# A Strassen linear layer in split f32: first product A12 B21, loads in that order, identity added by VectorE

**Profiler page.** The page is one execution under the profiler, slowest core; times in us unless marked ns, Lnnn a source line. Parts: engine busy times, 40 slices in busy tenths (PEclk is TensorE's granted clock), DMA queues, the critical chain, the costliest instruction groups (busy, mean ns, idle before and its releaser), DMA issues.

```text
span 188.0 us, 2287 instructions
## 1 busy us (share of the span) xinstructions
PE 177.2 (94%) x849; PEld 139.9 (74%) x849; DVE 117.3 (62%) x152; ACT 74.8 (40%) x99; POOL 21.5 (11%) x27
## 2 busy tenths in 40 slices
PE   7899999199999999999999999999999999999990
PEld 5687687058888887888888868868888887788870
DVE  4499799979999599960338219389690276420014
ACT  4269464014345858626312364141320745225000
POOL 1057132821012000000003020000000000000000
PEclk9999999969999999999999999999999999999999
DMA  5999994071002034583916930041000000503305
GB/s 123 314 398 382 386 380 144 28 251 59 0 0 112 0 75 154 200 242 132 243 76 216 209 136 0 0 165 63 0 0 0 3 0 11 214 0 115 112 0 223
DMA packets 12779, 24.28 MB, mean 129 GB/s; under 512 B 1760, under 2 KB 1760, under 8 KB 12768
## 3 DMA queue, kind: packets, MB, share of 16 engines
q1 hardware_dynamic: 11808, 20.98, 33.2%
q0 software_dynamic: 960, 3.15, 4.8%
HBM read 15.74 MB, written 8.39 MB: 128 GB/s over the span
## 4 chain that ended last, share of the span: by engine, by line
PE 74%; SPq 7%; DMA 6%; issue 4%; DVE 3%; ACT 3%; POOL 1%; DVEq 0%; ACTq 0%
PE g L727 13%; PE g L723 13%; PE g L719 12%; PE h L719 10%; PE h L723 10%; PE h L727 10%; DMA w_raw<-w 6%; PE h L771 4%; SPq L211 4%; ACT fa L363 3%; SPq L208 3%; PE h L778 2%; PE g L778 1%; DVE fa L595 1%; DVE fb L607 1%
## 5 line engine op out<-in xcount | busy, mean ns | idle before, releaser
L330 ACT ACTIVATE x_hi<-x_sb 128x1024 fp32r<-128x1024 f32 (+1 forms) x32 | 30.5, 952 | 52.8 <-PE g L719 17.2
L719 PE MATMUL g<-x_hi,w_hi 128*128 128x512 f32 x96 | 29.6, 401 | 0.6 <-DVE w_hi L630 0.6
L727 PE MATMUL g<-x_hi,w_lo 128*128 128x512 f32 x96 | 29.2, 396 | 0.0
L503 DVE TENSOR_TENSOR x_lo<-x_sb,x_hi 128x1024 fp32r<-128x1024 f32 (+1 forms) x20 | 20.1, 1005 | 14.4 <-ACT x_hi L330 14.4
L503 DVE TENSOR_TENSOR x_over<-x_sb,x_hi 128x1024 fp32r<-128x1024 f32 x12 | 14.7, 1224 | 15.7 <-ACT x_hi L330 15.6
L719 PEld LDWEIGHTS g<-x_hi,w_hi 128*128 128x128 f32 x96 | 18.4, 193 | 4.9 <-ACT x_hi L330 1.0
L719 PE MATMUL h<-x_hi,w_hi 128*128 128x512 f32 x64 | 21.7, 400 | 0.0
L727 PEld LDWEIGHTS g<-x_hi,w_lo 128*128 128x128 f32 x96 | 18.6, 194 | 4.0
L363 ACT ACTIVATE fa<-g,bias_sb 128x512 f32<-128x512 f32 x24 | 15.6, 687 | 13.8 <-PE g L778 8.8
L723 PE MATMUL h<-x_lo,w_hi 128*128 128x512 f32 x64 | 21.1, 390 | 0.0
L727 PE MATMUL h<-x_hi,w_lo 128*128 128x512 f32 x64 | 21.0, 389 | 0.0
(11 more groups left out here) (63 smaller groups left out, 230.3 us busy)
## 6 DMA issues: line engine op xcount, KB each, us to landing
x_sb<-x SPq DMA_DIRECT2D x32, 256.0 KB, 5.4
out<-fa SPq DMA_DIRECT2D x24, 256.0 KB, 2.4
w_raw<-w SPq DMA_DIRECT2D x16, 256.0 KB, 6.9
out<-fb SPq DMA_DIRECT2D x8, 256.0 KB, 2.9
a_raw<-lora_a,a_at POOLq DMA_INDIRECT x8, 4.6
b_raw<-lora_b,b_at POOLq DMA_INDIRECT x4, 6.1
idx_sb<-idx SPq DMA_DIRECT2D x1, 4.0 KB, 3.2
bias_sb<-bias SPq DMA_DIRECT2D x1, 4.0 KB, 3.2
```

The costliest lines, as they stand in the source:

```text
L330: nc.scalar.activation(x_high(s, p, k), x_source(p, k), ACT.Copy).then_inc(x_hi_done[p], 1)
L503: nc.vector.tensor_tensor(x_low(s, p, k), x_source(p, k), x_high(s, p, k).bitcast(F32), ALU.subtract).then_inc(x_lo_done[p], 1)
L719: return nc.tensor.matmul(bank[j][:], w_high(p, k)[:, j * P:(j + 1) * P], x_high(s, p, k), start=start, stop=False, skip_group_check=p in ...
L727: return nc.tensor.matmul(bank[j][:], w_low(p, k)[:, j * P:(j + 1) * P], x_high(s, p, k), start=False, stop=(k == HALF - 1), skip_group_ch ...
```

**Old kernel.**

| | before |
|---|---|
| time, median of 3 runs (lowest to highest) | 189.62 us (188.29 to 190.48) |
| profiled execution: its own time, its span | 189.78 us, 188.0 us |
| TensorE matmul busy | 177.2 us (94%) |
| VectorE busy | 117.3 us (62%) |
| ScalarE busy | 74.8 us (40%) |
| GpSimd busy | 21.5 us (11%) |
| share of TensorE in the chain that ended last | 74% |

**Task.**

```python
base_out = jnp.einsum('bti,oi->bto', x, W) + b          # x (8,256,1024), W (1024,1024), f32
A  = lora_As[adapter_mapping]                           # (8, 1024, 16)
Bm = lora_Bs[adapter_mapping]                           # (8, 16, 1024)
lora_h   = jnp.einsum('bti,bir->btr', x, A)
lora_out = jnp.einsum('btr,bro->bto', lora_h, Bm)
return x + base_out + lora_out * 2.0
```

**Modification.** A12 B21 becomes the first product, into h, and A11 B11 the second, into g; the loads of s = 0 follow that order. A12 needs no identity. The identity's diagonal blocks are added to A11 and A22 by VectorE (`add_one`), none by GpSimd. The index and bias loads move from SyncE's queue to GpSimd's, and GpSimd's gathers are spread between the weight loads. `h_of(s, 0)` goes into the bank g[3]. The bank-3 part of A11 B11 comes after the low-rank matmuls of h. The first eviction of h (with the bias) is ScalarE's `fh`, and `c11` adds g to it. The warm-up has 20 matmuls instead of 17. In s = 1 the x tiles B21 are loaded ahead of four stores.

```diff
-WARM, WARM_N = 17, 256
+WARM, WARM_N = 20, 256
-A11B11, A12B21, S1T1, S2T2, S3T3, A22T4, S4B22 = range(7)
+A12B21, A11B11, S1T1, S2T2, S3T3, A22T4, S4B22 = range(7)
-        HP_BANK = (3, 0)
+        HP_BANK = (g[3], h[0])
# SyncE: loads of s = 0
-                load_x(0, B11, k)
-                load_w(0, k, a11(k))
-                if k == 0:
-                    sp.dma_start(idx_sb[:], ...)
-                    sp.dma_start(bias_sb[:], bias)...
-            for k in range(HALF):
-                load_w(1, k, a12(k))
-                load_x(0, B21, k)
-            for k in range(HALF):
-                load_w(2, k, a21(k))
-                load_w(3, k, a22(k))
-                load_x(0, B12, k)
+                load_x(0, B21, k)
+                load_w(1, k, a12(k))
+            for k in range(HALF):
+                load_w(0, k, a11(k))
+                load_x(0, B11, k)
+            for pair in PAIRS:
+                for k in range(pair.start, pair.stop):
+                    load_w(2, k, a21(k))
+                    load_w(3, k, a22(k))
+                for k in range(pair.start, pair.stop):
+                    load_x(0, B12, k)
# GpSimd
-            for k in range(1, HALF):
-                pool.wait_ge(w_loaded[0][k], 16)
-                nc.gpsimd.tensor_tensor(diagonal(a11, k), diagonal(a11, k), ident[:], ALU.add)...
+            pool.wait_ge(x_loaded[B21][0], 16)
+            pool.dma_start(idx_sb[:], ...)
+            pool.dma_start(bias_sb[:], bias)...
             pool.wait_ge(at_made, 3)
             gather_a(0, 0)
+            for k in range(2):
+                pool.wait_ge(w_loaded[3][k], 16)
+            gather_b(0, 0)
+            for k in range(2, HALF):
+                pool.wait_ge(w_loaded[3][k], 16)
             gather_a(0, 1)
-            pool.wait_ge(x_loaded[B21][HALF - 1], 16)
-            gather_b(0, 0)
-            for k in range(HALF):
-                pool.wait_ge(w_loaded[3][k], 16)
-                nc.gpsimd.tensor_tensor(diagonal(a22, k), diagonal(a22, k), ident[:], ALU.add)...
             gather_b(0, 1)
+            pool.wait_ge(hq_first, ROWS + 1)
# ScalarE: f1 (evicts g) becomes fh (evicts h)
+                    act.wait_ge(h_done, 12 * s + j + 1)
+                    nc.scalar.activation(fa[:, j, :], h[j][:], ACT.Identity, bias=...).then_inc(h_read, 1)
             h_first(0, 0)
             act.wait_ge(s1_done, 1)
             high_w(S1T1, PAIRS[0])
             b_sign(0, 0)
+            hs_high(0, 0)
             act.wait_ge(t1_done, 1)
             high_x(0, S1T1, PAIRS[0])
-            hs_high(0, 0)
+            act.wait_ge(bias_loaded, 16)
+            fh(0)
# VectorE
+            def add_one(q, raw, k, added):
+                dve.wait_ge(w_loaded[q][k], 16)
+                nc.vector.tensor_tensor(diagonal(raw, k), diagonal(raw, k), ident[:], ALU.add).then_inc(added, 1)
             def make_s1(i):
+                for tile in (2 * i, 2 * i + 1):
+                    add_one(3, a22, tile, a22_added)
             def c11(s):
-                    nc.vector.tensor_tensor(fa[:, j, :], h[j][:], fa[:, j, :], ALU.add).then_inc(h_read, 1)
+                    nc.vector.tensor_tensor(fa[:, j, :], g[j][:], fa[:, j, :], ALU.add).then_inc(g_read, 1)
             make_s1(0)
+            add_h(0, 0)
             make_t1(0, 0)
-            add_h(0, 0)
+            hs_low(0, 0)
             split_b(0, 0)
             make_s1(1)
             make_t1(0, 1)
-            hs_low(0, 0)
             for k in PAIRS:
+                low_x(0, S1T1, k)
                 low_w(S1T1, k)
-            low_x(0, S1T1, PAIRS[0])
             c11(0)
-            low_x(0, S1T1, PAIRS[1])
# TensorE
-                product(s, A11B11, g, every, free=(g_read, 16 * s - 4), done=g_done)
+                product(s, A12B21, h, every, free=(h_read, 12 * s - 4))
                 h_of(s, 0)
-                product(s, A12B21, h, (0, 1, 2), free=(h_read, 12 * s - 4), more=True)
-                pe.wait_ge(hq_added, 6 * (2 * s + 1))
-                product(s, A12B21, h, (3,), again=True)
+                product(s, A11B11, g, (0, 1, 2), free=(g_read, 16 * s - 4), more=True, done=g_done)
                 low_rank_ready(s, 0)
                 for j in every:
                     low_rank(0, 0, j, h, h_done)
+                pe.wait_ge(hq_added, 6 * (2 * s + 1))
+                product(s, A11B11, g, (3,), again=True, done=g_done)
                 pe.wait_ge(h_read, 12 * s + 1)
                 h_of(s, 1)
```

More of the change, by code:

```diff
@@ L105, in lora_linear_kernel @@
         hs_cleared = sem("hs_cleared")
-        a11_added = [sem(f"a11_added{k}") for k in range(HALF)]
+        a11_added = sem("a11_added")
         a22_added = sem("a22_added")
@@ L156, in w_low @@
             return w_lo[:, p, k, :]
-        W_SOURCE = (a11, a12, a21, a11, a21, a22, a12)
-        X_SOURCE = (B11, B21, B11, B11, B12, B21, B22)
+        W_SOURCE = (a12, a11, a21, a11, a21, a22, a12)
+        X_SOURCE = (B21, B11, B11, B11, B12, B21, B22)
         def x_source(p, k):
@@ L216, in _ @@
             for k in range(HALF):
+                load_x(0, B21, k)
+                load_w(1, k, a12(k))
+            for k in range(HALF):
+                load_w(0, k, a11(k))
                 load_x(0, B11, k)
-                load_w(0, k, a11(k))
-                if k == 0:
-                    sp.dma_start(idx_sb[:], idx.to_broadcast([P, BATCH])).then_inc(idx_loaded, 16)
-                    sp.dma_start(bias_sb[:], bias).then_inc(bias_loaded, 16)
-            for k in range(HALF):
-                load_w(1, k, a12(k))
-                load_x(0, B21, k)
-            for k in range(HALF):
-                load_w(2, k, a21(k))
-                load_w(3, k, a22(k))
-                load_x(0, B12, k)
+            for pair in PAIRS:
[4 more added lines that the diff above has]
+                    load_x(0, B12, k)
             for k in range(HALF):
@@ L233, in _ @@
                 for j in range(HALF):
-                    sp.wait_ge(h_read, 12 * s + j + 1)
+                    sp.wait_ge(g_read, 16 * s + j + 1)
                     store(2 * s, j, fa[:, j, :], fa_stored[j])
@@ L250, in _ @@
                         load_x(s + 1, B12, k)
-                for j in range(HALF):
-                    sp.wait_ge(g_read, 16 * s + 12 + j + 1)
-                    store(2 * s, HALF + j, fa[:, j, :], fa_stored[j])
                 if s + 1 < SUPERS:
@@ L258, in _ @@
                         load_x(s + 1, B21, k)
+                for j in range(HALF):
+                    sp.wait_ge(g_read, 16 * s + 12 + j + 1)
+                    store(2 * s, HALF + j, fa[:, j, :], fa_stored[j])
                 for j in range(HALF):
@@ L297, in diff_b @@
                                         ).then_inc(b_diffed, 1)
-            pool.wait_ge(ident_made, 1)
-            for k in range(1, HALF):
-                pool.wait_ge(w_loaded[0][k], 16)
-                nc.gpsimd.tensor_tensor(diagonal(a11, k), diagonal(a11, k), ident[:], ALU.add
-                                        ).then_inc(a11_added[k], 1)
+            pool.wait_ge(x_loaded[B21][0], 16)
+            pool.dma_start(idx_sb[:], idx.to_broadcast([P, BATCH])).then_inc(idx_loaded, 16)
+            pool.dma_start(bias_sb[:], bias).then_inc(bias_loaded, 16)
             pool.wait_ge(at_made, 3)
             gather_a(0, 0)
-            gather_a(0, 1)
-            pool.wait_ge(x_loaded[B21][HALF - 1], 16)
-            gather_b(0, 0)
-            for k in range(HALF):
-                pool.wait_ge(w_loaded[3][k], 16)
-                nc.gpsimd.tensor_tensor(diagonal(a22, k), diagonal(a22, k), ident[:], ALU.add).then_inc(a22_added, 1)
+            for k in range(2):
[3 more added lines that the diff above has]
+                pool.wait_ge(w_loaded[3][k], 16)
+            gather_a(0, 1)
             gather_b(0, 1)
+            pool.wait_ge(hq_first, ROWS + 1)
             diff_b(0)
@@ L347, in h_first @@
                     rows, tokens = own(row)
-                    nc.scalar.activation(hq[rows, :], h[HP_BANK[c]][0:Q, tokens], ACT.Copy, scale=SCALING
+                    nc.scalar.activation(hq[rows, :], HP_BANK[c][0:Q, tokens], ACT.Copy, scale=SCALING
                                          ).then_inc(hq_first, 1)
@@ L364, in biased, with fh @@
                                      ).then_inc(g_read, 1)
-            def f1(s):
+            def fh(s):
                 for j in range(HALF):
+                    act.wait_ge(h_done, 12 * s + j + 1)
                     if s >= 1:
                         act.wait_ge(fa_stored[j], s * 3 * 16)
-                    biased(s, j, fa, 16 * s + j + 1, j)
+                    nc.scalar.activation(fa[:, j, :], h[j][:], ACT.Identity, bias=bias_sb[:, j:j + 1]
+                                         ).then_inc(h_read, 1)
             def f2(s):
@@ L388, in _ @@
             for k in range(HALF):
+                act.wait_ge(x_loaded[B21][k], 16)
+                high_x(0, A12B21, k)
```

(56 more changed lines are left out.)

**Forecast.** The prediction took TensorE to bound the kernel: 5.6 us won, minus 1.5 for the new wait, minus 1.3 between the supers, plus a little from the start and warm-up, about 3.6 us: 186.0 us, range 183.0 to 189.0.

**Effect.** Change in run time: +0.53%.

| | before | after |
|---|---|---|
| time, median of 20 runs (lowest to highest) | 190.25 us (188.29 to 191.42) | 190.96 us (189.85 to 192.73) |
| ratio after / before, 95% interval | | 1.0053 (1.003 to 1.0075) |
| profiled execution: its own time, its span | 189.78 us, 188.0 us | 190.2 us, 188.4 us |
| mean granted clock of TensorE | 0.990 | 0.984 |

A forecast was written before the change was run, and what follows sets the result against it.

The forecast's parts named there:

- 5.6 us could be won: Before the second h_of: TensorE's 4.1 us wait for c11 plus 1.5 us of lower clock, some 5.6 us to win.
- the size of the new wait: Ahead of the low-rank matmuls: TensorE waits for the gathered, split B rows, giving back 1 to 2 us.
- The loss between the supers: A12 B21 begins in h, just filled by S4 B22, and must wait for c12: about 1.3 us lost.
- The gain at the start: At the kernel's start: a little gained as index and bias loads leave the queue and the warm-up closes a gap.
- The strongest way to the other side: Later gather and fuller VectorE chain hold low-rank matmuls past 33 us; low-clock gap returns, c12 wait on top: 190.9 us.
- VectorE's fuller chain: VectorE's work up to the S2 products, hardly shrinking, might help hold the low-rank matmuls past 33 us.

**Why the forecast of a gain failed.**

The main cause of the measured outcome: TensorE's old wait of 4.1 us was replaced by a new one of 4.1 us, since the change issues the gather of the B rows, which the low-rank matmuls need, late: behind the second A22 tile. With that one gather issued early (13.87 us, not 20.17) and nothing else altered, the changed kernel took 185.27 us where it takes 190.96 us, 2.4% under the kernel before. As it is, the exchange of the two waits and a slightly earlier start won 0.8 us, and a new loss between the supers took 1.46 us.

- **That 5.6 us could be won was right.** The prediction read 4.1 us of waiting for `c11` (VectorE's addition that read the bank which the second `h_of` needs) and 1.5 us of lower clock in that `h_of` from the profile. In the changed kernel that wait is gone and the `h_of` takes 1.93 us, not 3.36. With the B gather issued early the gain is had: the fourth product, S2 T2, started at 44.94 us, against 51.61 us before.
- **The step that failed is the size of the new wait.** The prediction named the right wait (the low-rank matmuls need the gathered and split B rows) and the right moment for TensorE (28 us; it was 28.6). It gave the wait 1 to 2 us, with the rows used near 26 us and `split_b` (VectorE's split of them) done near 30 us. Measured: the rows were used at 28.84 us, `split_b` was done at 32.5 us, and the wait was 4.09 us. The work behind the landing was sized rightly: 4 us in the prediction, 3.65 us measured (28.84 to 32.49). What was mis-sized is the landing, by 2.8 us. A use at 26 us, less the 7.2 us that the prediction had read, puts the issue near 18.8 us; it came at 20.17 us, and the rows landed 8.6 us after it. The trace before could have warned of the first half: there GpSimd had the second A22 tile only at 20.99 us (the new load order brought it 0.8 us sooner), and 7.2 us behind that is 28.2 us. Behind the landing stood four steps on two engines, one of which, `hs_high` (ScalarE's split of the sums of `h_of`), was ready earlier but came after `b_sign` (its pass over the gathered rows) in ScalarE's program; with those two swapped the wait was 2.80 us and the time 188.86 us.
- **The lower clock behind the new wait was left out of the sum.** The prediction charged the old gap with a slow `h_of` behind it but let the new gap go free. It cost 1.41 us: 5.25 us from the low-rank matmuls to the second `h_of` with the wait, 3.84 us with the gather issued early and no wait. So the new wait took 5.5 us where 1.5 us had been set down. This is from one trace of each kernel: two of the twenty executions of the changed kernel show a mean clock of 1.000 and still took 189.85 and 190.85 us, and no trace shows where their time went.
- **The loss between the supers was right.** In s = 1 the first product, A12 B21, now starts in the banks that S4 B22 has just filled: 1.3 us forecast, 1.46 us measured (25.21 against 23.75 us for the same work). `c12` is VectorE's reading of those banks; with the last low-rank matmuls issued bank by bank, so that it could start sooner, 1.0 us came back.
- **The gain at the start was about 0.5 us.** The prediction's sum needs 0.8 us there (3.6 less 5.6 - 1.5 - 1.3). The second product began at 20.09 us against 20.58 us. By S2 T2, behind both gaps, the lead was 0.84 us (50.77 against 51.61 us): the exchanged waits, each with its lower clock, brought only the other 0.35 us.
- **The sum with the measured terms**: 0.84 - 1.46 = -0.6 us, a loss; the medians differ by 0.7 us, the spans of the two traces by 0.4 us.
- **The strongest way to the other side came close to what happened.** The prediction named it as how it might be wrong. It had the low-rank matmuls held past 33 us, the gap back at a low clock and the `c12` wait on top, at 190.9 us; they started at 32.65 us and the time was 190.96 us. That the time agrees to 0.1 us is luck: 190.9 is the first median of 189.62 us with 1.3 us added, the kernel before has 190.25 us over 20 runs, and the lead of 0.8 us was not in it. The other cause that it named, VectorE's fuller chain, was not at work.
- **VectorE's identity additions are not the cause of the new wait.** VectorE sat idle for 4.02 us in front of `hs_low` while the rows were on their way, and with the A22 additions back on GpSimd 3.62 us of TensorE's wait stayed. Whether they cost some tenths of a microsecond stays open: that kernel took 190.05 us, and its interval (ratio 0.9972 to 1.0036) just overlaps that of the changed kernel.

**What to carry to other kernels.**

When a change takes a wait off the critical path, look for the next operand of the same stage and follow it back to its DMA issue: a gather that was early enough for the old order may be what ends last in the new one. Date the new wait link by link, as issue, landing under the load of that stretch, and each in-order step behind it, and charge a gap that is merely moved with the lower clock that the old gap showed. Before a product is put first in the next round, see which of its PSUM banks were written last.

**What the runs showed of the hardware.**

- A gather of 128 rows of 4 KB, 512 KB, landed 8.6 us after its issue in the changed kernel (355 GB/s over that stretch, in all), 7.1 us after it in the kernel before (386 GB/s) and 7.6 us after it with the early issue (390 GB/s). The two later gathers of the same size in the changed kernel, issued at 32.77 and 57.53 us while about 110 GB/s were moving, took 4.9 and 4.2 us. The Trainium skill, "DMA: Bandwidth & Descriptors" (Anatomy of one DMA), gives a fit for a DMA issued by GpSimd, from which an estimate is 3.2 us (2.0 us and 512 KB at 436 GB/s). The measurements decide: beside the loads it took two to three times that, and 4.2 us at the least.
- The 4 KB index load took 6.3 us to land from GpSimd's queue where it took 3.2 us from SyncE's, issued earlier. In the five other kernels with it on GpSimd's queue it took 6.0 to 6.9 us. VectorE stood waiting for it for 1.75 us in the changed kernel and for up to 3.07 us in the others.
- The clock fell behind idle stretches of TensorE of 2.80 us (to 0.57 from 33 to 36 us, with `hs_high` ahead of `b_sign`), 4.09 us (to 0.55, changed kernel) and 4.12 us (to 0.56 from 37.1 to 41 us, kernel before); it stayed at 1.00 from 28 to 36 us where TensorE waited 0.27 us (early gather and bank-by-bank order together). How long it stayed low differed: the kernel with the bank-by-bank order had the same code as the changed kernel up to there, but needed 6.65 us from its low-rank matmuls to the second `h_of` (32.65 to 39.30 us), 1.4 us more.
